# Attention schedule of a fused tokenizer, attention and expert kernel: other step offsets, two PSUM tiles exchanged, one store later in the DMA queue

## The diff under test

The offsets move: LN1 from -29 to -30, EX from 20 to 22, MT from 14 to 13, LN2 from 40 to 42, HT from 46 to 53, RT from 48 to 58. The turned `hn2` goes to `MB` and the router's product to `MA`, and the waits that guard the two banks are rewritten accordingly. SP issues the store of `h` two steps behind LN2 in place of one before it, and the store of `hn2` seven behind it. In the DVE loop, `xT_lo` and `negmax_lo` stand at the front of a step, ahead of the row maxima. No arithmetic is added or removed.

```diff
-    LN1, XT, QP, KP, VP_, EX, MT, LN2, HT, RT = -29, -21, -18, -16, -12, 20, 14, 40, 46, 48
+    LN1, XT, QP, KP, VP_, EX, MT, LN2, HT, RT = -30, -21, -18, -16, -12, 22, 13, 42, 53, 58
...
-                b, r = due(t, LN2 - 1)
+                b, r = due(t, LN2 + 1)
                 if r == 0:
                     sp.wait_ge(h_done, b + 1)
                     sp.dma_start(out[b].rearrange("(t p) d -> p t d", p=P), hacc[:, tiles(b), :]).then_inc(h_out, 16)
-                b, r = due(t, HT)
+                b, r = due(t, LN2 + 7)
                 if r == 0:
                     sp.wait_ge(ln2_done, b + 1)
...
                 b, r = due(t, RT)
                 if r == 0:
                     pe.wait_ge(hT_done, b + 1)
-                    pe.wait_ge(k_lo, 2 * min(b + 6, B))
-                    pe.wait_ge(m_lo, min(b + 3, B))
+                    pe.wait_ge(q_lo, 2 * min(b + 7, B))
+                    pe.wait_ge(v_sum, min(b + 6, B))
...
-                        ins = pe.matmul(MB[:, 0, :], rw1s[:, kt, :], hn2T[:, kt, :], start=(kt == 0), stop=(kt == 1))
+                        ins = pe.matmul(MA[:, 0, :], rw1s[:, kt, :], hn2T[:, kt, :], start=(kt == 0), stop=(kt == 1))
...
# MT
-                    if b >= 3:
-                        pe.wait_ge(rh_done, b - 2)
+                    if b >= 4:
+                        pe.wait_ge(hT_done, b - 3)
...
# KP
-                        pe.wait_ge(rh_done, b - 5)
+                        pe.wait_ge(hT_done, b - 5)
...
# VP_
-                    if b >= 5:
-                        pe.wait_ge(hT_done, b - 4)
+                    if b >= 6:
+                        pe.wait_ge(rh_done, b - 5)
...
# HT
                     pe.wait_ge(ln2_done, b + 1)
-                    pe.wait_ge(q_lo, 2 * min(b + 6, B))
-                    pe.wait_ge(v_sum, min(b + 5, B))
+                    pe.wait_ge(k_lo, 2 * min(b + 6, B))
+                    pe.wait_ge(m_lo, min(b + 4, B))
...
-                            ins = pe.transpose(MA[:, kt, tt * P:(tt + 1) * P], hn2[:, tt, kt * P:(kt + 1) * P], ident[:])
+                            ins = pe.transpose(MB[:, kt, tt * P:(tt + 1) * P], hn2[:, tt, kt * P:(kt + 1) * P], ident[:])
...
# scalar
-                    A.activation(hn2T[:], MA[:], ACT.Copy).then_inc(hT_done, 1)
+                    A.activation(hn2T[:], MB[:], ACT.Copy).then_inc(hT_done, 1)
...
-                    A.activation(rh[:, b * S:(b + 1) * S], MB[:, 0, :], ACT.Copy).then_inc(rh_done, 1)
+                    A.activation(rh[:, b * S:(b + 1) * S], MA[:, 0, :], ACT.Copy).then_inc(rh_done, 1)
...
# vector: these two blocks move from behind the low part of the exponents to the front of the step
+                b, r = due(t, XT + 2)
+                if r == 0:
+                    v.wait_ge(xT_hi, b + 1)
+                    V.tensor_tensor(xT[1][:], MA[:], xT[0][:].bitcast(F32), ALU.subtract).then_inc(xT_lo, 1)
+                b, r = due(t, MT + 2)
+                if r == 0:
+                    v.wait_ge(m_hi, b + 1)
+                    V.scalar_tensor_tensor(mT[1][:], MB[0:H, 0, :], -1.0, mT[0][:].bitcast(F32), ALU.mult,
+                                           ALU.subtract).then_inc(m_lo, 1)
                 b, r = due(t, 0)
                 if b >= 0:
                     max_scores(b, r)
```

More of the change, by code:

```diff
@@ L867, in _ @@
                                     ALU.subtract).then_inc(pc_done, 1)
[L868 to L876, removed]
                 b, r = due(t, QP + 3)
```

## What the kernel has to compute

```python
h = tokenizer(x)                       # 16 images 256x256, three Haar levels, gated bands, synthesis
h = h + attention(layernorm(h))        # 16 batches of S=256 rows, D=256, H=16 heads of 16, causal softmax
h = h + ffn(layernorm(h))              # router D->128->16, top 32 rows per expert, 16 gated experts, weighted scatter-add

def attention(x):                      # per batch
    q, k, v = x @ Wq + bq, x @ Wk + bk, x @ Wv + bv
    scores = (q @ k.T + causal_mask) / sqrt(16)        # per head
    return softmax(scores) @ v
```

## Baseline

| | |
|---|---|
| median of 3 runs | 1262.06 us (1261.43 to 1266.23) |
| profiled execution, its own time | 1263.89 us |
| its span from first to last instruction | 1262.1 us |
| mean granted TensorE clock | 0.94 |
| busy: PE, PEld, DVE | 955.1, 817.0, 734.8 us |
| busy: ACT, POOL | 576.2, 672.9 us |
| first turn of the attention on PE; its last product | 168.0 us; 645.6 us |

### Profiler output for the unedited kernel

One profiled execution on the slowest core, in us unless ns is written; L12 is line 12 of the kernel. 1 busy time (PEld: TensorE's weight loads), 2 busy tenths in 40 slices (PEclk: granted clock), 3 DMA queues, 4 the chain that ended last, 5 costly groups with the idle time before them and its releaser, 6 DMA issues. The chain is left out here.

```text
span 1262.1 us, 18960 instructions
## 1 busy us (share of the span) xinstructions
PE 955.1 (76%) x6870; PEld 817.0 (65%) x6870; DVE 734.8 (58%) x1598; ACT 576.2 (46%) x1065; POOL 672.9 (53%) x582
## 2 busy tenths in 40 slices
PE   0000046778887888878752999999999999999996
PEld 0000045666766766666541888888888888888885
DVE  5999436568788787877445444444444454444541
ACT  0000011566667776766741454444444445444442
POOL 3454431445555655564633366666656576565753
PEclk9999988789999999998765999999999999999998
DMA  7221249756777567760031354554554555545433
GB/s 190 100 100 67 75 72 155 110 94 121 137 125 127 104 131 137 125 117 27 27 111 59 75 106 105 109 113 83 108 107 109 114 98 108 108 109 112 81 55 34
DMA packets 105950, 127.60 MB, mean 101 GB/s; under 512 B 12288, under 2 KB 92160, under 8 KB 104832
## 3 DMA queue, kind: packets, MB, share of 16 engines
q1 hardware_dynamic: 81280, 92.81, 33.9%
q0 software_dynamic: 24576, 33.57, 16.4%
HBM read 79.67 MB, written 46.14 MB: 100 GB/s over the span
## 5 line engine op out<-in xcount | busy, mean ns | idle before, releaser
L1034 POOL DMA_INDIRECT out<-y_rows,slot_row x128 | 203.0, 1586 | 192.5 <-ACT y_rows L1138 162.9
L1201 DVE TENSOR_TENSOR hidden<-silu_g,value_ps 128x512 f32<-128x512 f32 x128 | 88.1, 688 | 305.0 <-PE value_ps L1078 169.9
L451 POOL TENSOR_TENSOR probs_k<-probs_full,probs_k 128x512 f16<-128x512 f32 x128 | 157.5, 1231 | 180.1 <-ACT probs_k L720 179.8
L1146 ACT ACTIVATE silu_g<-gate_ps 128x512 f32<-128x512 f32 x128 | 76.7, 599 | 275.7 <-PE gate_ps L1078 275.7
L713 ACT ACTIVATE probs_full<-scoresT_ps,log 128x512 f32<-128x512 f32 x192 | 131.9, 687 | 133.8 <-PE scoresT_ps L593 75.5
L1023 POOL DMA_INDIRECT x_rows<-normed_scratch,slot_row x128 | 145.5, 1137 | 57.4 <-issue 38.7
L1092 PE MATMUL y_ps<-w_hi,hidden_lo 128*128 128x256 f32 x512 | 144.9, 283 | 0.0
L1092 PE MATMUL y_ps<-w_lo,hidden_hi 128*128 128x256 f32 x512 | 144.9, 283 | 0.0
L1092 PE MATMUL y_ps<-w_hi,hidden_hi 128*128 128x256 f32 x512 | 144.7, 283 | 0.0
L720 ACT ACTIVATE probs_k<-probs_full 128x512 f16<-128x512 f32 x192 | 119.8, 624 | 0.0
L796 DVE TENSOR_REDUCE row_max<-scores_ps 128x2 f32<-128x512 f32 x128 | 86.6, 678 | 44.8 <-PE scores_ps L577 44.5
(11 more groups left out here) (199 smaller groups left out, 2379.1 us busy)
## 6 DMA issues: line engine op xcount, KB each, us to landing
w_raw<-in_L_ffn_w SPq DMA_DIRECT2D x48, 512.0 KB, 4.0
q_stack<-q_scratch SPq DMA_DIRECT2D x96, 128.0 KB, 5.1
k_stack<-k_scratch SPq DMA_DIRECT2D x96, 128.0 KB, 8.0
x_tile<-in_x SPq DMA_DIRECT2D x4, 1024.0 KB, 7.0
h_scratch<-rec_tile SPq DMA_DIRECT2D x4, 1024.0 KB, 4.3
hacc<-h_scratch SPq DMA_DIRECT2D x4, 1024.0 KB, 5.5
q_scratch<-q_hi SPq DMA_DIRECT2D x16, 256.0 KB, 2.2
q_scratch<-q_lo SPq DMA_DIRECT2D x16, 256.0 KB, 2.5
```

The lines of the kernel that those rows point to most:

```text
L451: G.tensor_tensor(probs(b, 1, n), pf[N % 3][:].rearrange("p (a q) -> p a q", a=4 if n % 3 == 2 else 2), probs(b, 0, n), ALU.subtract).then ...
L1034: G.indirect_dma_start(out=rows, out_offset=bass.IndirectOffsetOnAxis(ap=idx[:, col:col + 1], axis=0), in_=ys[c][:, j, :], in_offset=None, ...
L1146: A.activation(sg[ft % 2][:], GP[ft % 2][:], ACT.Silu).then_inc(silu_done, 1)
L1201: V.tensor_tensor(hf[ft % 2][:], sg[ft % 2][:], VP[ft % 2][:], ALU.mult).then_inc(hf_done, 1)
```

## On the chip

Run time went down by 3.3%.

The changed kernel takes 1221.32 us (median of 4 runs, 1220.56 to 1221.50) beside 1262.43 us of the kernel before on the same chip: ratio 0.9665 (95% interval 0.9644 to 0.9686), 41 us less. The forecast was 1228 us, with a range of 1207 to 1251.

A forecast was written before the change was run, and what follows sets the result against it. No engine is full; PE and DVE stop each other in turn. Terms -25.5 - 19 - 4 + 5 + 4 + 3 = -36.5 on 1263.89, less 1.83, give 1225.6; 2.4 heavier for XT and QP: 1228 us, range 1207 to 1251.

The forecast's parts named there:

- Running batch: One batch of the attention's repeating pattern would take about 23.9 us for 25.98.
- HT, RT, -25.5: PE's waits for `hn2` and at the router's product, 21.6 and 3.9 us over the attention, both go.
- the 0 that was taken over the 0.54: RT's possible wait for `q_lo` of one step earlier, 0.54 us a batch: taken as 0, some 8 us kept for upper end.
- EX, -19: PE's 21.8 us of waits for the row maxima's DMA go, except 2.5 us left in the first batch.
- QP, -4: PE before q: a wait of about 1.0 us, behind outputs, replaces 1.38 for `xT_lo`; -4 us over twelve batches.
- XT, +5: PE turning `hn1`: a wait of about 1.0 us for `v_sum` replaces 0.64 a batch; +5 us over 13 batches.
- POOL's powers, +4: Both layer norms' powers share phase 8; DVE's wait grows from 0.8 to 1.9 at most, a third passed on: +4 us.
- Drain, +3: At the attention's end, two more steps without scores to pair with, about 1.5 us each: +3 us.
- The stalls only change place: Rival: RT, XT and POOL waits take back the gain as DVE pieces share phases; 1240 to 1253 us, chance 0.22.
- The ring between ACT and DVE: Slower rival: exponents, low parts and `xT_hi` wait in a closed chain, adding over 2.8 us a batch; 1270 us, chance 0.06.

The follow-up runs named there:

- the fastest kernel: Changed kernel with EX 21, LN2 41 and SP issuing the stack of k at KP+8, behind the maxima, not KP+5: 1189.94 us, ratio 0.9413.
- the square: Kernel before: 1263.7 us; only HT 53, RT 58: 1249.8; only the stack of k issued behind the maxima: 1237.9; both edits: 1202.3.
- HT and RT with k late: Kernel before with HT 53, RT 58, their banks exchanged, and the stack of k issued at KP+8, behind the maxima: 1202.3 us, ratio 0.9514.
- EX 20 with k late: Changed kernel with EX 20, LN2 40 and the stack of k issued at KP+8, behind the maxima, in place of KP+5: 1205.87 us, ratio 0.9550.

## Review

### Why the prediction was right, and where it was not

**Running batch: right.** 24.0 us measured, 23.9 forecast.

**HT, RT, -25.5: the waits went, as said.** L695 is left at 2.3 us in one place and L646 at 1.4 in two, all where the schedule empties. RT, now at phase 10, does not wait for `q_lo` in the running batches: with EX at 22 the 0 that was taken over the 0.54 held. With EX at 20 the wait is there (0.65 in the run with HT and RT alone), and in the fastest kernel, with EX at 21, too. Two things were wrong. The earlier trace rows end at 620 us, and the attention of the kernel before runs on to 645.6; over all of it L695 waits 26.5 us and L646 4.6:

```profile
PE mix_a_ps L695 <- DVE hn L852: 26.5, 16, 4.0
...
PE mix_b_ps L646 <- ACT hn2T L769: 4.6, 14, 0.7
```

So the term left out the last batches, 5.6 us. And that these waits are worth 25.5 us *by themselves* failed: alone the edit gave 14, since L591 waited more.

**EX, -19: direction right, mechanism incomplete.** L591 fell by 14.7 us. The step reckoned "5 us" from issue to landing, three more steps, and called SP busy with stacks only in the first batch. In fact SP issues the stacks ahead of the maxima in every batch, in the kernel before too, and the median landing in the changed kernel is 8.2 us (the listing of DMA issues, 300 to 480 us). What the two steps of EX buy is room in the ring through `k_lo` and SP: 14 steps from KP to the EX that follows in place of 12. In the earlier trace rows the ring was hidden, since HT and QP stalled PE long enough for the DMA to land; the square bears this out. The room is narrow: of the maxima issued at 405.93 the landing took 10.2 us, and PE's L591 came at 416.25, 0.1 us after it. So the terms for HT and EX are no sum of two separate things: the first pays in full only when the second is there. The change moves both, and so the forecast held.

The Trainium skill, "DMA: Bandwidth & Descriptors", section "Two DMAs through the same engine are not ordered", says that descriptors within one queue of one DMA engine start in order. The traces are in line with it, though they show landings and not starts: a 16 KB transfer lands 8.2 us after its issue behind the stack of k (5.5 in the kernel before) and 2.1 to 4.8 us with that stack behind it.

**QP, -4: the place right, the size not.** The stall of 1.38 became one of 1.30, not 1.0, at L622; over the attention L552 lost 17.2 us of waiting and L622 got 16.5 in phase 6, so the term is some -1:

```profile
359.11 0.59 ACT L742 ACTIVATE xT_hi<-mix_a_ps 128x512 fp32r<-128x512 f32 x1
...
359.73 0.69 DVE L860 TENSOR_TENSOR xT_lo<-mix_a_ps,xT_hi 128x512 fp32r<-128x512 f32 x1 [1.40 <-ACT xT_hi L742]
...
360.34 0.68 DVE L796 TENSOR_REDUCE row_max<-scores_ps 128x2 f32<-128x512 f32 x1
...
360.94 0.56 DVE L810 TENSOR_REDUCE vector_ps<-out_ps 128x128 f32<-128x384 f32 x1
...
361.75 0.36 PE L622 MATMUL out_ps<-v_ones,probs_k 128*128 128x49 bf16 x8 [1.30 <-DVE rden L812]
```

The chain runs as described: DVE idle at the head of the step for ACT, then the maximum, then the outputs, then PE. That the front place is a poor one was only half borne out: with `xT_lo` at its old place PE waits as long for it directly.

**XT, +5: right.** 0.80 at L655, released by `v_sum`, and 0.42 at L622 before it in phase 3: 1.2 a batch for the 1.0 that was forecast. Over the attention that is 0.9 more at L655 and 3.8 at L622 in nine batches.

**POOL's powers, +4: mis-sized.**

```profile
344.39 0.19 POOL L442 TENSOR_SCALAR var_eps<-mean_var 128x2 f32<-128x2 f32 x1
...
345.45 0.19 POOL L442 TENSOR_SCALAR var_eps<-mean_var 128x2 f32<-128x2 f32 x1
...
346.52 0.17 DVE L839 TENSOR_TENSOR vector_ps<-vector_ps,rstd_pow 128x2 f32<-128x2 f32 x1 [1.77 <-POOL rstd_pow L444]
346.80 0.68 DVE L796 TENSOR_REDUCE row_max<-scores_ps 128x2 f32<-128x512 f32 x1
...
347.63 0.63 PE L568 MATMUL scores_ps<-k_stack,q_stack 96*128 96x128 f32 x4 [0.74 <-DVE row_max L796]
```

Two powers in one step, DVE 1.77 late, the maximum behind it, and PE 0.74 late two steps on. Over the attention the waits of L568 for row maxima grew from 0.9 to 10.6 us, more than twice the term, and the run with LN1 at -31 gave 6 us back.

**Drain, +3: not seen.** From the end of the last score block to the start of the router's last product there are 49.2 us before and 46.6 after.

**Two errors that nearly cancel: the waits, and PE's busy time.** By waits the forecast had -25.5 - 19 - 4 + 5 + 4 = -39.5. Over the whole attention the trace gives for PE -24.2 at L695, -3.2 at L646, -14.7 at L591 behind the DMA, -17.0 at L552, +18.0 at L622, +0.9 at L655, +9.7 at L568 behind row maxima and +1.0 elsewhere: -29.5. So 10 us of the forecast's gain did not come from waits. What made up for it is a term that the sum left out. From 120 us to the router's last product, PE's busy time for the same matmuls fell by 14.0 us (the kernel before, then the changed one):

```profile
120.00:645.60 525.60, 373.94 (x3489) 304.44 (x3490) 355.23 (x927) 291.94 (x544) 262.16 (x248) 0.90 0.58 104
120.00:602.50 482.50, 359.90 (x3490) 295.54 (x3490) 352.17 (x927) 290.73 (x544) 262.81 (x248) 0.94 0.64 114
```

Waits and busy time together make up the 43.1 us by which the attention became shorter, but for rounding. That the forecast came so near is in this part luck: it had no term for what PE ran at. In the kernel before the granted clock was 0.60 from 229.4 to 236 us and 0.71 from 567.8 to 576, behind L591's waits of 5.65 and 3.59; it had fallen before they ended (0.50 from 222 to 229.4). It fell in running batches too, where it lengthened PE's work much more than the batch:

```profile
322.27:348.36 26.09, 22.13 (x225) 18.33 (x221) 21.10 (x56) 18.18 (x35) 15.16 (x16) 0.93 0.72 124
348.36:374.31 25.95, 20.88 (x225) 17.14 (x221) 20.91 (x56) 18.18 (x35) 15.13 (x16) 1.00 0.68 124
```

So the 14.0 us are a share of the account; what the clock by itself is worth in time no run shows.

**The rivals.** "The stalls only change place" was partly true, for QP, XT and POOL. The ring between ACT and DVE did not set the pace (a batch fell to 24.01 us), though ACT's exponent waited longer for DVE's low part: 22.2 us in 25 places from 300 to 500 us. A ring did exist, but through SP. The moves of MT and of `negmax_lo`, and LN1's step from -29 to -30, were not run by themselves.

### What to carry to other kernels

Where an engine's waits at two places take turns, find the ring, the closed chain of durations from one batch to the next, that runs through both, the DMA queue's own issue order included: removing one wait then yields little until the other goes, and the two together more than their sum. Before adding steps between a small transfer and its reader, look at what the issuing queue has ahead of it. In a schedule with a fixed pattern, list for each phase what an in-order engine must do, since moving one stage by two steps moves its pieces onto others.

### What the runs showed of the hardware

The same 16 KB transfer took 2.1, 4.8, 5.5 and 8.2 us from issue to landing (medians, 300 to 480 us: HT and RT with k late, EX 20 with k late, the kernel before, the changed kernel), the shorter two with the stack of k behind it, the second of these still close behind the stack of q. PE's busy time for the same matmuls ranged from 955.1 us in the kernel before to 927.7 in the fastest one, with the mean granted clock of the execution rising from 0.940 to 0.966. That mean is no measure by itself: the run with the store of `h` earlier has 0.895 and the changed kernel 0.956, at 941.9 and 941.7 us of busy PE, since its clock was low in the tokenizer, where PE has next to nothing to do.
